# Eight images: token norms with the linear layer and the dispatch to experts, as two stages or as one interleaved stage

## The edit

The two stages become one, `finish`. The chunk steps are now unrolled, s from 0 to 22, and between them lie the parts of the dispatch: front(g) and note(g) at the end of step 2g+6, one step after chunk 2g+1 has been added to X; the payload and choose(g) in step 2g+7; counts(g) and place_rows(g) in step 2g+8. PE's order within a step is now s-4, s-2, counts, s, s-1, s-3, front. p_t, p_r and p_c2 have one buffer instead of two, and both norms share one p_v; new waits go with that. The Exp of the logits' difference moves from between the payload halves to the start of the next step. PE waits for all nine constants of the dispatch before step 0. The bodies of `note`, `choose`, `place_rows`, `counts` and of POOL's loop are unchanged but for the buffers.

```diff
-def feed_forward(nc, d, X, XA, const):
+def finish(nc, d, X, XA, const, ew, table, slots):
     LAGS = 4
+    NT = 2 * TPC
+    GRP = IMAGES
+    NR = 23
+    AHEAD = 6
+    STEPS = 2 * (GRP - 1) + AHEAD + 3
...
-        p_t = [[ps(nc, st, f"m_pt{h}{q}") for q in range(2)] for h in range(2)]
-        p_r = [ps(nc, st, f"m_pr{h}") for h in range(2)]
-        p_b = ps(nc, st, "m_pb")
+        p_c1 = [ps(nc, st, f"l_pc1{k}") for k in range(2)]
+        p_c2 = ps(nc, st, "l_pc2")
+        p_v = ps(nc, st, "l_pv")
+        p_l = ps(nc, st, "l_pl")
+        p_t = [ps(nc, st, f"m_pt{q}") for q in range(2)]
+        p_r = ps(nc, st, "m_pr")
...
+        def group(s, back):
+            g, odd = divmod(s - AHEAD - back, 2)
+            return g if not odd and 0 <= g < GRP else None
...
+                for dst, src in ((lin, "w_lin"), (vec, "mid_vec")):
+                    sp.dma_start(dst[:], d[src]).then_inc(lin_in, 16)
...
-                    h = g % 2
-                    if g >= 2:
-                        pe.wait_ge(paid, (g - 2) * 2 + 2)
+                    pe.wait_ge(finished, 2 * g + 2)
+                    if g:
+                        pe.wait_ge(paid, g * 2)
                     for q in range(2):
                         for t in range(TPC):
-                            last = pe.transpose(p_t[h][q][:, t * P:(t + 1) * P], tile(g, q * TPC + t), ident[:])
+                            last = pe.transpose(p_t[q][:, t * P:(t + 1) * P], tile(g, q * TPC + t), ident[:])
                         last.then_inc(turned, 1)
-                    if g >= 2:
-                        pe.wait_ge(route, (g - 2) * NR + 9)
-                    if g == 0:
-                        pe.wait_ge(wr_out, 1)
+                    if g:
+                        pe.wait_ge(route, (g - 1) * NR + 9)
                     for t in range(NT):
-                        last = pe.matmul(p_r[h][:, t * EXPERTS:(t + 1) * EXPERTS], tile(g, t), wrc[:],
+                        last = pe.matmul(p_r[:, t * EXPERTS:(t + 1) * EXPERTS], tile(g, t), wrc[:],
                                          start=True, stop=True)
                     last.then_inc(judged, 1)
...
+                def step(s):
+                    k = s % 2
+                    c = s - 4
+                    if within(c):
+                        pe.wait_ge(squared[1], c + 1)
+                        pe.wait_ge(inverted[0], min((c + 3) * 2 - 1, 2 * NCH - 1))
+                        pe.matmul(p_v[:], ones[:], sq2[k][:], start=True, stop=True).then_inc(varied[1], 1)
+                    c = s - 2
+                    if within(c):
+                        pe.wait_ge(scaled[0], c + 1)
+                        if c:
+                            pe.wait_ge(clipped, c)
+                        pe.matmul(p_l[:], lin[:], xs[k][:], start=True, stop=True).then_inc(layered, 1)
+                    g = group(s, 2)
+                    if g is not None:
+                        counts(g)
+                    c = s
+                    if within(c):
+                        if c >= 2:
+                            pe.wait_ge(scaled[0], c - 1)
+                        n, h = divmod(c, 2)
+                        pe.matmul(p_c1[k][:], center[:], XA[:, n, REACH + h * CH:REACH + (h + 1) * CH],
+                                  start=True, stop=True).then_inc(centered[0], 1)
+                    c = s - 1
+                    if within(c):
+                        pe.wait_ge(squared[0], c + 1)
+                        if c:
+                            pe.wait_ge(inverted[0], c * 2 - 1)
+                        if c >= 3:
+                            pe.wait_ge(inverted[1], (c - 3) * 2 + 1)
+                        pe.matmul(p_v[:], ones[:], sq1[1 - k][:], start=True, stop=True).then_inc(varied[0], 1)
+                    c = s - 3
+                    if within(c):
+                        pe.wait_ge(added, c + 1)
+                        if c:
+                            pe.wait_ge(scaled[1], c)
+                        pe.matmul(p_c2[:], center[:], y[1 - k][:], start=True, stop=True).then_inc(centered[1], 1)
+                    g = group(s, 0)
+                    if g is not None:
+                        front(g)
+                pe.wait_ge(lin_in, 32)
+                pe.matmul(p_l[:, 0:1], lin[:], b1, start=True, stop=True).then_inc(bias_made, 1)
                 pe.wait_ge(w_in, 16 * NW)
-                pe.matmul(p_b[:, 0:EXPERTS], center[:], wr[:], start=True, stop=True).then_inc(wr_made, 1)
-                front(0)
-                for g in range(GRP):
-                    if g + 1 < GRP:
-                        front(g + 1)
-                    counts(g)
+                pe.matmul(p_r[:, 0:EXPERTS], center[:], wr[:], start=True, stop=True).then_inc(wr_made, 1)
+                pe.wait_ge(bias_out, 1)
+                pe.wait_ge(wr_out, 1)
+                for s in range(STEPS):
+                    step(s)
...
+                pe.wait_ge(route, (GRP - 1) * NR + 9)
...
-                        if c:
-                            act.wait_ge(tops, g + 1)
-                            act.activation(ex[:], dif[:], ACT.Exp).then_inc(power, 1)
...
+                def step(s):
+                    k = s % 2
+                    g = group(s, 2)
+                    if g is not None:
+                        act.wait_ge(tops, g + 1)
+                        act.activation(ex[:], dif[:], ACT.Exp).then_inc(power, 1)
+                    if within(s - 4):
+                        invert(s - 4, 1, sq2[k])
+                    c = s - 2
+                    if within(c):
+                        if c == 0:
+                            act.wait_ge(bias_out, 1)
+                        act.wait_ge(layered, c + 1)
+                        if c >= 2:
+                            act.wait_ge(centered[1], c - 1)
+                        act.activation(y[k][:], p_l[:], ACT.Relu, bias=blin[:]).then_inc(clipped, 1)
+                    if within(s):
+                        square(s, 0, p_c1[k], sq1[k])
+                    if within(s - 1):
+                        invert(s - 1, 0, sq1[1 - k])
+                    if within(s - 3):
+                        square(s - 3, 1, p_c2, sq2[1 - k])
+                    g = group(s, 1)
+                    if g is not None:
+                        rows_out(g)
+                for s in range(STEPS):
+                    step(s)
...
-                note(0)
-                for g in range(GRP):
-                    choose(g)
-                    if g + 1 < GRP:
-                        note(g + 1)
-                    place_rows(g)
+                def step(s):
+                    k = s % 2
+                    c = s - 4
+                    if within(c):
+                        dve.wait_ge(inverted[1], c * 2 + 2)
+                        dve.scalar_tensor_tensor(z[k][:], p_c2[:], g2, sq2[k][:], ALU.mult, ALU.mult)\
+                           .then_inc(scaled[1], 1)
+                        dve.wait_ge(scaled[1], c + 1)
+                        cols = X[:, c * CH:(c + 1) * CH]
+                        dve.scalar_tensor_tensor(cols, z[k][:], b2, cols, ALU.add, ALU.add).then_inc(finished, 1)
+                    c = s - 2
+                    if within(c):
+                        dve.wait_ge(clipped, c + 1)
+                        dve.scalar_tensor_tensor(y[k][:], y[k][:], b1, xs[k][:], ALU.add, ALU.add)\
+                           .then_inc(added, 1)
+                    c = s - 1
+                    if within(c):
+                        dve.wait_ge(inverted[0], c * 2 + 2)
+                        if c >= 2:
+                            dve.wait_ge(layered, c - 1)
+                        dve.scalar_tensor_tensor(xs[1 - k][:], p_c1[1 - k][:], g1, sq1[1 - k][:],
+                                                 ALU.mult, ALU.mult).then_inc(scaled[0], 1)
+                    g = group(s, 1)
+                    if g is not None:
+                        choose(g)
+                    g = group(s, 2)
+                    if g is not None:
+                        place_rows(g)
+                    g = group(s, 0)
+                    if g is not None:
+                        note(g)
+                for s in range(STEPS):
+                    step(s)
...
-            feed_forward(nc, d, X, XA, const)
-            dispatch(nc, d, X, const, ew, table, slots)
+            finish(nc, d, X, XA, const, ew, table, slots)
```

More of the change, by code:

```diff
@@ L1609, in dispatch @@
-def dispatch(nc, d, X, const, ew, table, slots):
-    NT = 2 * TPC
-    GRP = IMAGES
-    NR = 23
-    with ExitStack() as st:
-        center, ident = const.center, const.ident
         upper = sb(nc, st, "m_upper", [P, P])
@@ L1765, in counts @@
                 def counts(g):
-                    h = g % 2
                     pe.wait_ge(route, g * NR + 8)
                     bothf = both[:].rearrange("p t e -> p (t e)")
-                    pe.matmul(p_r[h][:, COUNTS:2 * COUNTS], upper[:], bothf, start=True, stop=True)
```

(21 more changed lines are left out.)

147 lines of the change are left out of this document (20 added, 127 removed).

## The program it belongs to

```
h   = layer_norm(XA) * ln1_g + ln1_b            # per token, over 128 channels
y   = relu(h @ W_lin + b_lin) + h
X   = X + layer_norm(y) * ln2_g + ln2_b
# dispatch to experts, two per token
n      = layer_norm(X)
logits = n @ Wr + br ;  top 2 of 8 experts, softmax over the two
# each token's normed row goes to its two experts' regions in DRAM
```

## Where the time went without the edit

| | |
|---|---|
| median of 3 runs | 1702.34 us |
| the profiled execution: own time / span | 1692.67 / 1690.8 us |
| PE busy | 1260.1 us (75%) |
| DVE busy | 1038.5 us (61%) |
| ACT busy | 761.8 us (45%) |
| POOL busy | 625.5 us (37%) |
| TensorE clock granted, mean | 0.87 |

### Its profile

How to read it: one execution, slowest core, us unless ns; L and a number is a source line. 1 busy time by engine, 2 the same in 40 slices (tenths; PEclk the granted TensorE clock), 3 DMA queues, 4 the chain that set the end, 5 groups by cost and what they waited for, 6 DMA issues and landing times. The chain is left out here.

```text
span 1690.8 us, 43089 instructions
## 1 busy us (share of the span) xinstructions
PE 1260.1 (75%) x13859; PEld 837.2 (50%) x13860; DVE 1038.5 (61%) x2372; ACT 761.8 (45%) x2019; POOL 625.5 (37%) x678
## 2 busy tenths in 40 slices
PE   4972888888889757987987887965320379999974
PEld 1541334334344215665665664425220369999972
DVE  5996998988987214776675674655432434444434
ACT  1214344344443342654554554864121147777650
POOL 2000878888888300000000000004555735655550
PEclk9985999999999986999998997985555589999995
DMA  3000000000000000000000000013111112222229
GB/s 109 0 0 11 1 1 0 0 0 0 0 0 1 5 25 2 4 4 4 3 3 3 3 3 4 0 44 144 43 39 42 59 49 68 68 67 68 66 62 287
DMA packets 56951, 54.72 MB, mean 32 GB/s; under 512 B 10336, under 2 KB 48736, under 8 KB 56440
## 3 DMA queue, kind: packets, MB, share of 16 engines
q1 hardware_dynamic: 46071, 31.12, 6.3%
q0 software_dynamic: 8448, 17.58, 3.1%
q10 hardware_dynamic: 2304, 4.20, 0.7%
HBM read 29.93 MB, written 23.00 MB: 31 GB/s over the span
## 5 line engine op out<-in xcount | busy, mean ns | idle before, releaser
L2085 ACT ACTIVATE e_hT<-e_ph,e_b 128x128 f32<-128x128 f32 x544 | 155.0, 368 | 75.1 <-PE e_ph L2042 57.9
L1722 POOL MEMSET m_total<- 128x8 f32 x1 | 0.1, 109 | 496.0 <-POOLq L1487 496.0
L433 POOL TENSOR_TENSOR s_pc<-s_wide,VP 128x512 f32<-128x512 f32 x112 | 156.8, 1400 | 53.6 <-ACT s_wide L506 47.0
L1326 ACT ACTIVATE a_E<-a_E,a_nm 128x96 f32<-128x96 f32 x512 | 142.7, 362 | 68.1 <-DVE a_nm L1402 67.8
L424 POOL TENSOR_TENSOR s_acc<-s_acc,s_pb 128x512 f32<-128x512 f32 x112 | 153.5, 1371 | 40.7 <-DVE s_pb L585 39.0
L656 PE MATMUL s_pbc<-s_AT,s_sel 120*128 120x512 bf16 x400 | 135.6, 389 | 39.9 <-DVE s_pa L585 26.8
L667 PE MATMUL s_pout<-s_pa,s_opT 128*128 128x512 f32 x288 | 151.7, 608 | 0.0
L2053 PE MATMUL e_py<-e_w,e_hT 128*128 x1088 | 147.8, 279 | 4.4 <-ACT e_hT L2085 2.1
L2042 PE MATMUL e_ph<-e_xT,e_w1s 128*128 128x128 f32 x1088 | 147.0, 278 | 0.3 <-DVE e_w1s L2114 0.3
L2023 POOL DMA_INDIRECT picks<-e_yw,e_rows x136 | 134.4, 988 | 22.6 <-POOL e_tick L2021 18.2
L506 ACT ACTIVATE s_wide<-s_pbc 128x512 f32<-128x512 f32 x112 | 66.7, 596 | 164.8 <-PE s_pbc L656 162.0
(11 more groups left out here) (219 smaller groups left out, 2582.3 us busy)
## 6 DMA issues: line engine op xcount, KB each, us to landing
e_rows<-slots SPq DMA_DIRECT2D x136, 66.0 KB
c_y<-picks SPq DMA_DIRECT2D x32, 256.0 KB
X<-in_x SPq DMA_DIRECT2D x8, 512.0 KB, 8.4
e_w<-in_w SPq DMA_DIRECT2D x2, 2048.0 KB, 12.5
out<-c_o ACTq DMA_DIRECT2D x16, 256.0 KB
picks<-e_yw,e_rows POOLq DMA_INDIRECT x136
slots<-m_pay,m_pos POOLq DMA_INDIRECT x128
m_pad<-in_c_pad SPq DMA_DIRECT2D x1, 1056.0 KB, 4.8
```

Source lines behind the costliest of these rows:

```text
L433: nc.gpsimd.tensor_tensor(prod_c[k][:].rearrange("p (a b) -> p a b", a=HALF), wide[k][:].rearrange("p (a b) -> p a b", a=HALF), window(n, ...
L1326: act.activation(E[u % 2][:, o, :], E[u % 2][:, o, :], ACT.Exp, bias=nm[:, u % 2, o:o + 1]).then_inc(powered, 1)
L2085: ins = act.activation(hT[j % 2][:, q, :], p_h[j % 2][:, q * P:(q + 1) * P], ACT.Gelu, bias=b1[:, bass.ds(e, 1), q:q + 1].rearrange("p o h ...
```

## Measured

Run time went down by 2.6%.

The changed kernel took 1656.83 us (median of four runs, 1650.45 to 1658.71) beside 1702.16 us for the kernel before (1693.06 to 1702.55) on the same chip: ratio 0.974, 95% interval 0.970 to 0.978. It is 45 us faster. The profiled execution took 1650.45 us with a span of 1648.6, 42.2 less than the span of before.

The account below looks back on a forecast made before the run. Dispatch bound by POOL's issue rate, the time until the first label and late labels. Stage end 1115 + 1.2 + 7 x 21.0 + 20.4 + 3.5 = 1287 against 1324.7 free of hold-up: gain 37, 1665 us; range 1640 to 1716.

Parts of the forecast that it names:

- A: Likeliest case: neither kernel is held up in the timed runs, or both lose the same; gain 37 us, 1665 us; chance 0.42.
- the hold-up: While POOL issues scatters, other engines are held up at reporting instructions; DVE is busy only 15% after the first 9.2 us.
- B: Rival: hold-up real but milder on the new stream, 27 us an image (23 to 31); gain 32, 1670 us; chance 0.22.
- D: Rival: only the old kernel is held up; gain 74 us, 1628 us; chance 0.06.
- C: Rival: hold-up real and now catches every image instead of every second, 34.5 us an image; slower, 1710 us; chance 0.30.
- The 9.7 us: Old kernel's profiled execution, 1692.67 us, was 9.7 us below the runs' median, taken as evidence against a recording costing 30 us.
- Norm step: One pass of the norms' longer loop with one p_c2 buffer: 5.1 us, against 4.2 to 4.3 before.
- First label: Image 0's label, letting POOL start under the norms: 1114 to 1120, taken as 1115, against 1156.6; 42 us gained.
- Single buffers: One p_t and p_r make front(g) wait for the payload of g-1: no cost while norm steps cover it.
- The last images: Last two images, with no norms left as cover: at most 5.8 us of payload twice, behind POOL's 20.4.
- Tail: After the last issue: tables and pad writes fit under the last image, leaving 3.5 us for landing and border, against 7.8 before.
- POOL held by DVE: DVE's operations lengthening POOL's scatter issues: costed at zero; at worst 3 us an image, 21 us in all.

Follow-up runs that it names:

- no_overlap: Changed kernel with AHEAD = 20 instead of 6, so the merged code runs without any overlap: 1719.3 us, ratio 1.016 to the kernel before.
- labels_first: Kernel before with eight payload and row buffers instead of two, POOL waiting for all eight images' labels before its first scatter: 1741.4 us, ratio 1.024.
- sparse: Kernel before with a 128x128 memset on POOL after each scatter, which POOL waits for; scatters 1.47 us apart instead of 1.27: 1693.6 us, ratio 0.995.
- tiny64: Kernel before with 64 one-column memsets added on DVE in each image: 1714.5 us, ratio 1.007.
- spaced128: Changed kernel with a 128x128 memset on POOL after each scatter, scatters 1.47 us apart: 1649.2 us, ratio 0.969 to the kernel before.

## Looking back

### Why the prediction was right, and where it wasn't

**The number.** 1656.8 lies in the range and 8 us from the forecast, and it is faster, as 0.71 had it. That the gain comes from POOL starting under the norms was right: 38 us earlier, and without overlap no gain at all (`no_overlap`). The mechanism was not A in its plain form. A's step "neither is held up in the timed runs" is what failed: the hold-up is in the timed runs (`labels_first`, `sparse`). What came about is A's bracket, both lose about the same. My sum for the old kernel free of it ended at 1324.7, 36.7 us before the real 1361.4; the one for the new kernel at 1287, 34 us before the real 1321.4. That the two shortfalls cancel stands in A's bracket, but nothing in the prediction works it out, so the nearness of the number to 1665 is in good part luck. By mechanism B happened: the hold-up is real and milder on the new stream, with 25.1 us an image in the mean (24.3 the most frequent), inside its 23 to 31. B's own sum at 25.1 ends at 1315.8; of the missing 5.6 us the later first label is 3.8. Two bounds of the range were added up wrong: half way from A to D is 1646.5, not 1640, and C with 37 us an image is 1719.5, not 1716. 1656.8 lies inside either way.

**The 9.7 us.** "The profiled execution is 9.7 us shorter than the median, which speaks against a recording" was no argument, as the timed runs carry records as well. By the rule cited from the Trainium skill ("NOTIFIC — the notification-queue block", 7.1), a full pipeline inside the record block pushes back on its producer. The 0.70 us clots on DVE would suit that, but `sparse` and `tiny64` show only that POOL's density brings them on, not whose path is full.

**C, slower.** Its 34.5 us an image rested on 9.2 us free and then 15%. Both were read as properties of time. In `tiny64` the onset followed the instructions and not the time. In the held part the changed kernel got 33 instructions through in 17.7 us, 1.9 in a us against 1.25 in the earlier trace rows, and as the norms' operations are long, these 33 carry 7.3 us of work. B's reason was this one. Why the rate is higher as well isn't shown. C's "every image is caught" was nearly right: POOL waited before images 1 to 5 and 7.

**Terms.** First norm matmul: 1059 forecast, 1060.7 measured, behind a wait of 8.6 us for the constants. Norm step: 5.1 forecast, 5.62 measured, half a microsecond too short. (The 0.86 us of a matmul stands in none of the rows named for it; in the trace of before it is the distance from one start to the next, 1069.18 to 1070.04.) First label: 1114 to 1120 forecast, 1118.8 measured, but by two misses that cancel. Step 6's xs came at 1096.3 where 1089 to 1095 was forecast, and step 8's only 17.7 us behind it instead of 21:

```profile
1096.32 0.75 DVE L1888 SCALAR_TENSOR_TENSOR l_xs<-l_pc,l_vec,l_sq 128x512 f32<-128x512 f32 x1 [0.38 <-ACT l_sq L1715]
...
1114.02 0.75 DVE L1888 SCALAR_TENSOR_TENSOR l_xs<-l_pc,l_vec,l_sq 128x512 f32<-128x512 f32 x1 [0.44 <-ACT l_sq L1715]
```

Between PE's `p_v` matmuls the same loop is 18.7 us, from 1098.17 to 1116.91. The term at fault for 2.4 us of it is the front, 1.91 + 3.42, taken from rows at clock 0.50; at the norms' clock it was 1.04 + 1.85:

```profile
1059.79 0.59 PE L1690 MATMUL m_pr<-m_wr,k_center 128*128 128x8 f32 x2 [8.60 <-DMA m_br<-in_br]
1060.74 3.75 PE L1667 MATMUL l_pc<-XA,k_center 128*128 128x512 f32 x4 [0.35 <-DVE m_wrc L1775]
...
1095.59 1.04 PE L1628 MATMUL m_pt<-k_ident,X 128*128 128x128 f32 x8
1096.47 1.85 PE L1634 MATMUL m_pr<-m_wrc,X 128*128 128x8 f32 x16
1098.17 1.10 PE L1652 MATMUL l_pv<-l_sq,k_ones 128*128 128x512 f32 x2
...
1116.91 1.10 PE L1652 MATMUL l_pv<-l_sq,k_ones 128*128 128x512 f32 x2
```

**What I costed at nothing.** Single buffers and the wait for landed scatters: in `spaced128` POOL never waits for a label after the first, so they cost nothing there; neither was tried by itself. The last images: my "at most 5.8 us twice" missed what the account above would give: with no pause before image 6 DVE gets nothing in advance, and image 7's statistics fall wholly into the held part:

```profile
1266.68 0.58 DVE L1786 BATCH_NORM_AGGREGATE m_mv<-m_stats 128x2 f32<-128x6 f32 x7 [5.92 <-remote]
1268.05 0.18 DVE L1786 BATCH_NORM_AGGREGATE m_mv<-m_stats 128x2 f32<-128x6 f32 x1 [0.80 <-issue]
1277.20 0.17 DVE L1789 TENSOR_SCALAR m_spread<-m_mv 128x8 f32<-128x8 f32 x1 [8.97 <-remote]
1277.28 0.16 DVE L1790 TENSOR_SCALAR m_spread<-m_mv 128x8 f32<-128x8 f32 x1
1280.51 0.17 DVE L1796 SCALAR_TENSOR_TENSOR m_nb<-m_mv,m_inv 128x8 f32<-128x8 f32 x1 [3.06 <-issue]
```

Tail: 3.5 forecast, 3.8 measured from the last issue's end at 1317.6. The pad writes took 10.0 us in place of 35.2, as they began 1 us into image 7, behind the 12.35 us silence; that the silence is the reason fits the account, and wasn't tried.

**POOL held by DVE.** Costed at zero. Issues after, over the stage (ns min/median/max):

```profile
L1612 POOL DMA_INDIRECT slots<-m_pay,m_pos x128: 957/962/1494, 1119.7 to 1316.6; - x128
```

The median rose by 4 ns from the earlier trace rows. The rule of an exclusive port from the Trainium skill ("SBUF — State Buffer", Who interferes with whom), by which up to 21 us could go, finds little here. Seven issues do take about 0.5 us more (1.45 to 1.49 us, the longest 1494 ns), and with POOL never waiting `spaced128` needs 24.0 to 24.6 us an image beside norm steps and 23.6 without, some 3 us in all; that DVE causes it wasn't tried.

### What to carry to other kernels

Before work is overlapped with a stretch of back-to-back indirect DMA issues, look at whether the other engines get their instructions in it: pauses on "issue" or "remote" in small operations, all on one grid. If they are held up, space the issues out; here 0.2 us more on each of 128 scatters made the kernel before 9 us faster, and the changed one's runs lay within 3 us of each other in place of 8 and 14. And price a matmul at the clock of the stage that it moves into, not of the one that it leaves.

### What the runs showed of the hardware that I had not expected

With scatters of 128 rows 1.27 us apart the instructions of DVE come in clots 0.70 us or a multiple apart, after some 60 in advance (`tiny64`); at 1.34 us the hold-up is still there, and at 1.47 us DVE has none of it. In `tiny64` it outlasts POOL's last issue of an image by 2.8 us. Slowing POOL by 16% sped the kernel before up by 9 us (`sparse`); the changed one's median went from 1656.8 to 1649.2, but in different sets, so that gain is less certain. What lies between POOL's issues and the other engines' instructions, a path of descriptors, of instructions or of records, stays open.
